# Both heads' scores and maxima as products of 64 rows, side by side, with the remainder keys as a sixth tile

**Profile.** The page is one execution under the profiler, slowest core; times in us unless marked ns, Lnnn a source line. Parts: engine busy times, 40 slices in busy tenths (PEclk is TensorE's granted clock), DMA queues, the critical chain, the costliest instruction groups (busy, mean ns, idle before and its releaser), DMA issues.

```text
span 411.9 us, 5475 instructions
## 1 busy us (share of the span) xinstructions
PE 374.4 (91%) x1725; PEld 228.1 (55%) x1725; DVE 262.4 (64%) x458; ACT 222.7 (54%) x391; POOL 214.0 (52%) x148
## 2 busy tenths in 40 slices
PE   0759599999999999999999999999999999989976
PEld 0437447474747474746465656556565745346552
DVE  5965937484847575756575757575666657278654
ACT  2667356564746564747474747464655557218330
POOL 3363943848475666657484839393939292200000
PEclk9987879999999999999999999999999999999999
DMA  6403020302021202020202020212112000150061
GB/s 191 141 19 80 0 59 16 71 25 60 25 59 28 59 25 59 25 61 25 65 21 66 21 65 19 65 34 50 49 37 51 14 6 2 39 174 2 4 200 57
DMA packets 17334, 21.33 MB, mean 52 GB/s; under 512 B 3021, under 2 KB 11713, under 8 KB 17315
## 3 DMA queue, kind: packets, MB, share of 16 engines
q1 hardware_dynamic: 17027, 21.03, 19.8%
q10 hardware_dynamic: 288, 0.07, 0.1%
HBM read 11.40 MB, written 0.59 MB: 29 GB/s over the span
## 4 chain that ended last, share of the span: by engine, by line
issue 46%; PE 22%; POOL 18%; DVE 7%; ACT 4%; DMA 1%; POOLq 1%; DVEq 0%
POOL SUM L354 7%; POOL SUM L359 5%; PE psO L1071 3%; POOL SUM L365 3%; POOL wq_lo L338 2%; PE psT L974 2%; PE psT L1054 2%; PE psO L974 1%; PE psT L1055 1%; DVE nm L710 1%; PE psM L961 1%; PE psJ L998 1%; PE psJ L963 1%; PE psM L963 1%; PE psM L962 1%
## 5 line engine op out<-in xcount | busy, mean ns | idle before, releaser
L365 POOL TENSOR_TENSOR SUM<-SUM,PR 128x1024 f32<-128x1024 f32 x45 | 106.5, 2366 | 4.8 <-ACT PR L461 0.9
L461 ACT ACTIVATE PR<-psT 128x512 f32<-128x512 f32 x128 | 76.0, 596 | 41.2 <-PE psT L1055 41.2
L354 POOL TENSOR_TENSOR SUM<-PR 128x1024 f32<-128x1024 f32 x16 | 37.9, 2372 | 111.2 <-ACT PR L461 102.7
L1054 PE MATMUL psT<-QA,KA 128*128 128x512 f32 x192 | 86.1, 449 | 3.0 <-ACT PR L461 0.6
L1055 PE MATMUL psT<-QB,KB 66*128 66x512 f32 x192 | 76.9, 400 | 0.0
L1071 PE MATMUL psO<-PR,V 128*64 128x512 f32 x320 | 71.4, 592 | 0.0
L710 DVE TENSOR_REDUCE nm<-psM 128x1 f32<-128x672 f32 x64 | 54.8, 856 | 18.2 <-PE psM L1024 18.2
L710 DVE TENSOR_REDUCE nm<-psJ 128x1 f32<-128x672 f32 x64 | 54.8, 856 | 9.2 <-PE psJ L1024 8.0
L1054 PEld LDWEIGHTS psT<-QA,KA 128*128 128x128 f32 x192 | 36.6, 191 | 27.5 <-issue 14.7
L677 DVE TENSOR_TENSOR QA<-psM,QA 64x512 fp32r<-64x512 f32 x32 | 22.1, 690 | 41.9 <-ACT QA L418 41.7
L1071 PEld LDWEIGHTS psO<-PR,V 128*64 128x64 f32 x320 | 23.0, 137 | 45.7 <-issue 45.7
(11 more groups left out here) (205 smaller groups left out, 572.5 us busy)
## 6 DMA issues: line engine op xcount, KB each, us to landing
KA<-KA SPq DMA_DIRECT2D x30, 168.0 KB, 2.5
PR<-comb_rows SPq DMA_DIRECT2D x32, 128.0 KB, 3.0
QB<-QA SPq DMA_DIRECT2D x15, 256.0 KB, 3.3
wqk<-in_wqkv SPq DMA_DIRECT2D x16, 128.0 KB, 2.2
wv<-in_wqkv SPq DMA_DIRECT2D x16, 64.0 KB, 1.9
wop<-in_wo SPq DMA_DIRECT2D x16, 64.0 KB, 1.8
w1s<-in_w SPq DMA_DIRECT2D x1, 544.0 KB, 4.7
w3s<-in_w SPq DMA_DIRECT2D x1, 544.0 KB, 5.8
```

What stands on the lines that cost most here:

```text
L354: nc.gpsimd.tensor_tensor(s[:, :, :], pr[:, 0], pr[:, 1], ALU.add).then_inc(sum_step, 1)
L365: nc.gpsimd.tensor_tensor(s[:, :, :], s[:, :, :], pr[:, t], ALU.add)\
L461: last = nc.scalar.activation(PR[par][:, (n - 1) // 2, (n - 1) % 2, :], src, ACT.Exp, scale=SCALE)
L1054: nc.tensor.matmul(dst, KA[par][:, h, lo:lo + P], QA[par][:, h, :], start=j == 0, stop=False)
```

**Timings so far.**

| | before |
|---|---|
| median of 3 runs | 412.54 us |
| profiled execution: time / span | 413.6 us / 411.9 us |
| granted TensorE clock, mean | 0.983 |
| busy: TensorE / VectorE / ScalarE / GpSimd | 374.4 / 262.4 / 222.7 / 214.0 us |
| attention unit in the middle of the run, from one q projection to the next | 192.28 to 212.17 us |
| one exponential of 128 x 512, ScalarE | 596 ns |
| a unit's transfers between partitions | two of 168 KB, one of 256 KB |

**Task.**

```python
lat = layernorm(layernorm(x))          # 2 x 512 x 128, queries, and keys too
ctx = where(mask, context, first token), normalized
q, k, v = lat @ Wq, concat(ctx, lat) @ Wk, concat(ctx, lat) @ Wv
sim = q @ k.T * 64 ** -0.5             # per batch and head, 512 x 666
alphas = softmax(sim - max(sim))
x = x + (alphas @ v) @ Wo
...
x = x + routed_ffn(layernorm(x))       # 16 experts of 64, best 4 of the best 2 groups, and one shared
```

**Patch.** The two heads' queries lie in one tile, head 0 on partitions 0 to 63 and head 1 on 64 to 127, and so do the keys. High and low parts have tiles of their own. A maximum or a score is now a pair of products of 64 rows, one for each head, into two banks. A score tile covers both heads and takes four pairs: high with high, high with low, low with high, and the row of maxima with a row of ones. The maxima use the high parts alone, in pieces of 128 queries by 336 keys of both heads; the two pieces of keys are joined by a minimum of the negated maxima. The remainder keys are the first 32 columns of a sixth key tile of 128, whose other columns are masked. One exponential takes 128 x 1024. The order of a unit on TensorE is new: key projection, values, query projection, output product of the unit before the last, weighted values, then maxima and scores. V is projected in the unit that uses it. The transfers between partitions are gone.

```diff
+KEY_AT = [0] + [RW + P * t for t in range(KT - 1)]
...
+    QH = [sb(f"QH{u}", [P, S], F32R) for u in range(2)]
+    QL = [sb(f"QL{u}", [P, S], F32R) for u in range(2)]
+    KH = [sb(f"KH{u}", [P, KEYS], F32R) for u in range(2)]
+    KL = [sb(f"KL{u}", [P, KEYS], F32R) for u in range(2)]
+    QR = sb("QR", [P, S], F32R)
+    KR = sb("KR", [P, P], F32R)
...
+    nm2 = sb("nm2", [P, QT, 2, 2])
+    nmw = sb("nmw", [P, QT, 2, DH])
...
-    psM = pb("psM", 2)
-    psJ = pb("psJ", 2)
-    psT = pb("psT", 2)
-    psO = pb("psO", 1)
-    psX = pb("psX", 1)
-    psMJ = [t[:, :].rearrange("p (a n) -> p a n", a=2) for t in (psM, psJ)]
-    ld_x, ld_c, ld_s, ld_k, ld_w, ld_f = (sem(n) for n in ("ld_x", "ld_c", "ld_s", "ld_k", "ld_w", "ld_f"))
+    psX = [pb(f"psX{a}", 2) for a in range(2)]
+    psS = [pb(f"psS{a}", 2) for a in range(2)]
+    left = [t[:, 0:512] for t in psX]
+    right = [t[:, 512:1024] for t in psX]
...
+    def value_bank(u):
+        return psS[1][:, 0:512] if isinstance(u, int) and u == UNITS - 1 else left[1]
+    def out_bank(u):
+        return {UNITS - 2: right[1], UNITS - 1: psS[1][:, 512:1024]}.get(u, right[0]) if isinstance(u, int) else right[0]
...
-        def move_parts(u):
-            par = u % 2
-            for h in range(2):
-                cols = slice(RW * h, RW * h + KEYS)
-                sp.wait_ge(k_hi, 2 * u + h + 1)
-                sp.dma_start(KA[par][DH:P, h, cols].bitcast(F32), KA[par][0:DH, h, cols].bitcast(F32)).then_inc(k_moved, 16)
-            sp.wait_ge(q_hi, 2 * u + 2)
-            sp.dma_start(QB[par][0:DH, :, :].bitcast(F32), QA[par][0:DH, :, :].bitcast(F32)).then_inc(q_moved[par], 16)
...
+            pool.wait_ge(exp_done, u * STU + 2)
+            nc.gpsimd.tensor_tensor(s[:, :, :], pr[:, 0], pr[:, 1], ALU.add).then_inc(sum_step if tiles > 2 else sum_done, 1)
             for t in range(2, tiles):
-                pool.wait_ge(exp_done, u * STU + 3 + 2 * t)
-                pool.wait_ge(sum_step, step + 1 + t)
+                pool.wait_ge(exp_done, u * STU + t + 1)
+                pool.wait_ge(sum_step, u * (KT - 2) + t - 1)
...
+            nc.scalar.activation(QH[nb][:, :], left[0], ACT.Copy).then_inc(q_hi, 1)
+        def k_high(u, nb):
+            act.wait_ge(k_done, u + 1)
+            nc.scalar.activation(KH[nb][:, :].rearrange("p (a n) -> p a n", a=2), key_halves, ACT.Copy).then_inc(k_hi, 1)
...
+        def v_copy(u, par):
             act.wait_ge(v_done, u + 1)
-            nc.scalar.activation(V[nb][:, :, :].rearrange("p k n -> p (k n)"), bank[:, 0:KT * P], ACT.Copy)
-            for h in range(2):
-                r = slice(RW * h, RW * h + REM)
-                last = nc.scalar.activation(VR[nb][r, DH * h:DH * h + DH],
-                                            bank[r, KT * P + DH * h:KT * P + DH * h + DH], ACT.Copy)
-            last.then_inc(v_out, 1)
+            nc.scalar.activation(V[par][:, :, :].rearrange("p k n -> p (k n)"), psS[1][:, 0:KT * P], ACT.Copy).then_inc(v_out, 1)
...
+            bias = {0: dict(bias=kbias[:, 1, b:b + 1]), 1: dict(bias=kbias[:, 0, b:b + 1])}.get(n, {})
+            nc.scalar.activation(PR[par][:, n, :, :].rearrange("p h s -> p (h s)"), psS[n % 2][:, :], ACT.Exp, scale=SCALE, **bias)\
+                .then_inc(exp_done, 1)
+        def rows(u):
             act.wait_ge(mrow_done, u + 1)
-            for h in range(2):
-                last = nc.scalar.activation(QB[par][DH:DH + 2, h, :], psX[0:2, :], ACT.Copy)
-            last.then_inc(rows_out, 1)
+            nc.scalar.activation(QR[:, :], right[1], ACT.Copy).then_inc(rows_out, 1)
...
-            rows(u, par)
+            k_high(u + 1, other)
+            v_copy(u, par)
             q_high(u + 1, other)
-            k_high(u + 1, other, 0)
-            k_high(u + 1, other, 1)
+            rows(u)
             if split:
                 weights_high(u + 2)
-            exp_tile(u, par, b, 0)
-            exp_tile(u, par, b, 1)
-            v_copy(u + 1, other, psJ)
-            for n in range(2, 6):
-                exp_tile(u, par, b, n)
-            for n in range(6, STU):
+            for n in range(KT):
...
+            nc.vector.tensor_tensor(QL[nb][:, :], left[0], QH[nb][:, :].bitcast(F32), ALU.subtract).then_inc(q_lo, 1)
...
+        def maxima(u, ns, joint=True):
+            if joint:
+                dve.wait_ge(joined, u)
             for n in ns:
                 dve.wait_ge(sm_done, u * 2 * QT + n + 1)
-                nc.vector.tensor_reduce(nm[:, n % QT, n // QT:n // QT + 1], psMJ[n % 2][:, :, 0:HALF], AX.XY, ALU.max,
-                                        negate=True).then_inc(max_done, 1)
+                nc.vector.tensor_reduce(nm2[:, n // 2, n % 2, :], psX[n % 2][:, :].rearrange("p (h n) -> p h n", h=2)[:, :, 0:HALF],
+                                        AX.X, ALU.max, negate=True).then_inc(max_done, 1)
+        def join(u):
+            dve.wait_ge(max_done, (u + 1) * 2 * QT)
+            if not isinstance(u, int) or u > 0:
+                dve.wait_ge(mrow_done, u)
+            nc.vector.tensor_tensor(nmw[:, :, :, 0], nm2[:, :, 0, :], nm2[:, :, 1, :], ALU.min).then_inc(joined, 1)
...
+            k_low(u + 1, other)
             q_low(u + 1, other)
-            k_low(u + 1, other)
+            if pb is not None:
+                add_out(u - 2, pb)
             if prev:
                 invert(u - 1)
                 norm_out(u - 1)
             else:
                 dve.wait_ge(pre_pe, 3)
-                latents_turned(1, psX[:, 0:S])
-            maxima(u + 1, range(0, 5))
-            if prev:
-                add_out(u - 1, pb)
-            else:
+                latents_turned(1, left[1])
                 dve.wait_ge(pre_pe, 4)
                 dve.wait_ge(kv_ready, 3)
-                context_turned(1, psX[:, 0:RW + P])
-            maxima(u + 1, range(5, 2 * QT))
+                context_turned(1, right[0][:, 0:RW + P])
+            maxima(u + 1, range(2 * QT))
+            join(u + 1)
...
+            for t, at in enumerate(KEY_AT):
+                last = nc.tensor.matmul(psS[1][:, P * t:P * t + P], kvT[:, b, at:at + P], wv[:, :], start=True, stop=True)
+            last.then_inc(v_done, 1)
+        def max_scores(u, par, n):
+            t, a = divmod(n, 2)
+            for h in range(2):
+                r = slice(DH * h, DH * h + DH)
+                last = nc.tensor.matmul(psX[n % 2][:, 512 * h:512 * h + HALF], QH[par][r, P * t:P * t + P],
+                                        KH[par][r, HALF * a:HALF * a + HALF], start=True, stop=True)
...
+        def next_max(u, par, ns):
+            for n in ns:
                 pe.wait_ge(max_done, u * 2 * QT + n - 1)
-            for a in range(2):
-                lo = RW * h + HALF * a
-                last = nc.tensor.matmul((psM, psJ)[n % 2][:, 512 * a:512 * a + HALF], QA[par][:, h, P * t:P * t + P],
-                                        KA[par][:, h, lo:lo + HALF], start=True, stop=True)
-            last.then_inc(sm_done, 1)
+                max_scores(u, par, n)
...
+                last = nc.tensor.transpose(right[1][:, P * t:P * t + P], nmw[:, t, :, :].rearrange("p h d -> p (h d)"), idf[:, :])
...
+        def score_tile(u, par, n):
+            if n >= 2:
+                pe.wait_ge(exp_done, u * STU + n - 1)
+            cols = slice(KEY_AT[n], KEY_AT[n] + P)
+            parts = [(KH[par][:, cols], QH[par]), (KH[par][:, cols], QL[par]), (KL[par][:, cols], QH[par]), (KR[:, :], QR)]
+            for j, (k, q) in enumerate(parts):
+                for h in range(2):
+                    r = slice(DH * h, DH * h + DH)
+                    last = nc.tensor.matmul(psS[n % 2][:, 512 * h:512 * h + S], k[r, :], q[r, :], start=j == 0,
+                                            stop=j == len(parts) - 1)
             last.then_inc(st_done, 1)
...
+        FIRST_J, LAST_J = range(KT - 1), range(KT - 1, KT)
+        def unit(u, par, nb, vb, prev=True, prev_out=True):
             other = 1 - par
             pe.wait_ge(wq_low, u + 1)
+            if prev:
+                pe.wait_ge(exp_done, u * STU - 1)
+            project_k(nb)
+            if prev:
+                pe.wait_ge(exp_done, u * STU)
+            project_v(u, vb)
             pe.wait_ge(max_done, u * 2 * QT + 2 * QT - 1)
             project_q(nb)
-            if not first:
+            if prev_out:
+                project_out(u - 2)
+            max_rows(u)
+            if prev:
+                weigh_values(u - 1, other, FIRST_J)
+                denominators(u - 1, other)
+                weigh_values(u - 1, other, LAST_J)
+            else:
+                pe.wait_ge(pool_normed, 2 * QT)
+                turn_latents(1, left[1])
+                pe.wait_ge(con_normed, 1)
+                turn_context(1, right[0])
+                pe.wait_ge(kv_ready, 4)
+            pe.wait_ge(q_lo, u + 2)
+            if prev_out:
                 pe.wait_ge(acc_done, u - 1)
+            max_scores(u + 1, other, 0)
```

(208 more changed lines are left out.)

196 lines of the change are left out of this document (50 added, 146 removed).

**Forecast.** TensorE was taken to bound the attention stage; 1.2 us from maxima and 0.7 us from waits, less 0.2 us for imperfect overlap, gave 1.7 x 16 = 27 us, plus 3 us at the start: 383 us, range 370 to 402.

**Effect.** Faster: a run takes 5.8% less time than it did.

The kernel takes 388.86 us (median of 4 runs, 387.58 to 390.68) and took 412.62 us before (median of 4). The ratio is 0.942, with a 95% interval of 0.940 to 0.944: 23.8 us less. The profiled execution took 387.58 us with a span of 385.8 us, at a mean granted clock of 1.000; the other three had 0.982 to 0.990 and took 1.2 to 3.1 us more. An execution that fell into the chip's slower state is left out of the ratios.

What follows compares the result with a forecast made beforehand.

Steps and rivals of the forecast that it cites:

- TensorE is the limit: Attention stage: TensorE idle only 4.5 us before the denominators over all units, so taking work from it wins time.
- The two row halves run at the same time: Maxima: two 64-row products, one per head, overlap, so a maximum costs 0.155 us, 1.2 us less per unit; scores unchanged.
- 0.7 us a unit from the gaps between tiles: TensorE's waits between tiles and around the output product, estimated at 0.7 us a unit, should mostly go.
- 1.7 us a unit, times 16, and 3 us at the start: Whole kernel: 27 us over 16 units, and 3 us from copies and loads ahead of the first maxima.
- VectorE's last maxima just fit: End of a unit: 6.9 us of VectorE reductions stand beside about 5 us of products and 2.2 us of projections.
- The slower side: Score products: row halves do not run together, 5.6 x 16 = 89 us more, 495 us in all; slower given 0.10.

**Why the prediction was right.**

The forecast was 383 us (370 to 402), the kernel takes 388.86 us, down from 412.6 us.

**Main cause.** The kernel before was held by two things of nearly equal length. TensorE's work filled 19.55 us of the unit of 19.86 us, and a loop through GpSimd closed at the full 19.86 us: 7.30 us from the denominators to the first sum, 12.38 us of sums, 0.18 us to the next denominators. The change shortened both. Two 64-row products that run at once made each maximum 0.155 us shorter, 1.24 us a unit. The new order let the first sum start 5.42 us after the denominators, so that the loop allows 17.7 us. The saving on TensorE alone is worth little: with one product for each maximum put into the old order the kernel took 411.1 us (before 413.2), its unit stayed at 19.86 us, and the wait for the sums grew from 4.5 to 10.8 us. With 2.6 us of additions taken off GpSimd as well it took 399.1 us, and a unit 18.8 us. The other half, GpSimd relieved alone, was not run; that it is worth no more than the 4.5 us of waiting is argued from the trace.

**"TensorE is the limit": half right.** TensorE was busy 97.6 us of the 100 us from 100 to 200 us, but the 0.3 us of waiting for GpSimd in each unit was read as a small loss. It was the sign of a second limit that touched. The prediction checked only that GpSimd's five additions take as long as before, and not when they can start. The sum came out because the change happened to open that loop too: that part of the hit was luck.

**"The two row halves run at the same time": right.** A pair of 336 columns took 0.155 us and a pair of 512 columns 0.23 us, as forecast. The scores came out equal, 24 pair times. With maxima on all 128 rows, which can't overlap, the kernel took 425.1 us; 1.24 us of its 2.3 us more a unit is the overlap, the rest the switches between 64 and 128 rows.

**"0.7 us a unit from the gaps between tiles": wrong in its place.** The stretch of scores and maxima went from 8.8 us (10.95 us between the first score and the next unit, less 1.26 for V and 0.86 for the output product) to 7.7 us. That is 1.1 us, a little less than the maxima gave, so the gaps stayed: beside what the products' own pace makes, 0.8 us before and 0.9 us after. What came instead was 0.5 us between the first weighted value and the first product behind the denominators (6.7 to 6.2 us), 0.3 us of it the wait for GpSimd.

**"1.7 us a unit, times 16, and 3 us at the start": the count was mis-sized.** Between the turning of the maxima of unit 1 and that of unit 15 TensorE took 279.5 us before and 256.7 us after: 1.63 us a unit, but in 14 units, 22.8 us. Everything ahead became 5.3 us shorter. This compares one execution of each kernel, and TensorE's granted clock was 0.79 from 20 to 36 us and 0.50 from 50.0 to 55.7 us in the one before, and 1.00 throughout in the one after, so some of the 5.3 us is the clock of these executions and not the change. Everything behind, which I had booked as a gain too, became 2.1 us longer: the output product of the unit before it and the denominators of a fourth key tile (3.65 us of products, 2.80 before) now stand there, as does the last unit's V, and TensorE waits 0.69 and 1.32 us for exponentials in the last unit. Without that V the kernel took 388.3 us, no clear gain, so which of these makes the 2.1 us stays open. 5.3 + 22.8 - 2.1 = 26.1 us is the difference of the two spans to 0.1 us. The medians differ by 23.8 us, since the profiled execution of the kernel before lay 1.0 us above its median and that after 1.3 us below it.

**"VectorE's last maxima just fit": right.** TensorE's products waited for a maximum 2.2 us in the whole run, 1.8 us of it once, in the start. Its weight loads, counted apart, waited 12.7 us for maxima, part of it behind running products and part of it in the gaps that stayed.

**The slower side** (halves that don't overlap, 495 us) didn't come. Its 89 us on top of 412.5 us make 502 us, not 495; the prediction doesn't say where the other 7 us go.

**What to carry to other kernels.**

When an engine is over 90% busy and still waits a little for the same other engine in every round, follow that engine's loop once around and add it up; if it is as long as the round, work saved on the busy engine turns into waiting. Put heads of 64 side by side in the rows of the array, and keep all products between them in the same row form, since each switch costs (here 0.4 us there and back). Count the rounds that really repeat, and price the first and last ones by themselves.

**What the runs showed of the hardware.**

**A short operation of VectorE held by GpSimd.** The minimum that joins the maxima has 8 elements on each partition and takes 1.7 us on average (0.66 to 1.93). Timelines of VectorE and of GpSimd after:

```profile
192.19 1.79 DVE L649 TENSOR_TENSOR nmw<-nm 128x8 f32<-128x8 f32 x1
```
```profile
189.10 9.73 POOL L352 TENSOR_TENSOR SUM<-SUM,PR 128x1024 f32<-128x1024 f32 x4
```

The join ends at 193.98 us, and GpSimd's second addition of that row ends at about 189.10 + 9.73 / 2 = 193.97 us. The Trainium skill, page "SBUF — State Buffer", section "Who interferes with whom", says that a VectorE instruction with two inputs in SBUF contends with a GpSimd instruction that reads SBUF. The trace agrees: all 16 joins end within 0.05 us of the end of a GpSimd addition or subtraction, the one of 0.66 us too, which began 0.63 us before such an end. No run took GpSimd away to test it. Here it costs little: TensorE's products waited for the join 0.2 us in all, its weight loads 3.6 us.

**The order within row halves.** With four products of one head ahead of four of the other, both heads' first products still started 0.11 us apart, and the kernel took 391.6 us, where products started strictly in their order would have given 440 us or more, by the estimate made before the run. The Trainium skill, page "TensorE: Matmul & The Clock Gate", section "The mechanism", says that products are never reordered; the starts in this trace don't follow the kernel's order between the two row halves. The measurement decides, with one reservation: that the stream was reordered before it ran isn't excluded.

**Switching the row form.** Maxima of 128 rows among scores of 64 rows cost 0.4 us a visit beyond their columns, 2.05 us over the scores and maxima of a unit; that kernel took 425.1 us.

**A pause and the clock.** Windows of the kernel before (length, TensorE, its weight loads, VectorE, ScalarE, GpSimd, granted clock, DMA):

```profile
45.00:50.00 5.00, 0.29 (x2) 0.00 (x0) 4.93 (x5) 0.74 (x2) 4.63 (x4) 0.88 0.00 0
50.00:55.70 5.70, 5.49 (x17) 4.07 (x17) 1.77 (x3) 2.79 (x5) 4.84 (x3) 0.50 0.00 0
```

TensorE did nearly nothing for 5 us, and then ran 5.7 us at half its clock, 1.2 GHz. The new order has no such pause in the first unit. But a fall of the clock isn't tied to the order alone. The kernel with four products of one head ahead of four of the other differs from the kernel after only there, and neither has reached its scores by 28 us. Windows from 20 to 28 us, first of that kernel, then of the kernel after:

```profile
20.00:28.00 8.00, 4.37 (x14) 2.24 (x15) 7.30 (x14) 4.09 (x6) 5.99 (x7) 0.52 0.00 0
```
```profile
20.00:28.00 8.00, 4.24 (x13) 2.10 (x14) 7.40 (x15) 4.10 (x6) 5.85 (x7) 1.00 0.00 0
```

With nearly the same work one execution was granted about half the clock there, and the other the full one. So one profiled execution doesn't say what a start is worth.
